# An eight-core kernel of attention and feed-forward layers: context loads and projections first, the norm weights in one later table, and sixteen matmuls over zeros at the head of TensorE's program

## The chip, the cores and the metric

The kernel runs on all 8 cores of one Trainium2 chip. Each core works on 4 of the 32 sequences (256 tokens of 256 features) with its own copy of all weights; the cores exchange nothing. The metric is the device time of the slowest core, in microseconds (us). Three runs of the kernel before gave 192.69, 194.42 and 194.89 us; the median is 194.42 us. The profile is of one execution.

## The reference, cut to what matters

```python
def _L0_xattn_ref(x, h_ctx_kv, wq, wk, wv, wo, wk_ctx, wv_ctx, q_norm_w, k_norm_w):
    q = (x @ wq).reshape(B, L, 16, 128)
    k = (x @ wk).reshape(B, L, 4, 128)
    v = (x @ wv).reshape(B, L, 4, 128)
    q = rms_norm(q, q_norm_w); k = rms_norm(k, k_norm_w)
    k_ctx = rms_norm((h_ctx_kv @ wk_ctx).reshape(B, T, 4, 128), k_norm_w)
    v_ctx = (h_ctx_kv @ wv_ctx).reshape(B, T, 4, 128)
    q = q * cos + rotate_half(q) * sin
    k = k * cos + rotate_half(k) * sin
    # softmax over [context keys, own keys under a causal mask], then @ wo

x = x + _L0_xattn_ref(_layernorm(x), ctx, ...)       # the change is in this part
x = x + _L0_ffn_ref(_layernorm(x), factors, bias)
x = x + _L1_xattn_ref(_layernorm(x), ctx, seg_id, ...)
x = x + _L1_ffn_ref(_layernorm(x), ...)
```

## The kernel before

The instruction lists of the five engines are written out by hand, one after the other, and joined by semaphores. An engine runs its list in order, so whatever stands behind a waiting instruction waits too.

**Tiles.** The 256 tokens are 2 tiles (t) of 128. The keys and queries of layer 0 are made in 12 chunks (`CHUNKS`): "c" is context keys, "s" own keys, "q" the queries of four heads. A chunk is 128 tokens by 512 columns and fills one PSUM bank. Before the change the order is c0, s0, q00, q01, q02, c1, s1, q03, q10 to q13, in two banks `q_ps` by turns.

**The way of a chunk.** `project` (TensorE) multiplies. For "c" it is 2 float32 matmuls of 512 columns (L1319); each of them stands in the trace as 2 records. For "s" and "q" it is 6 fp32r matmuls (`matmul3`, L111 to L113) of a high and a low half of both sides. `square` (ScalarE, L571) squares with a sum for each head, `mean_squares` (VectorE, L946) scales the sums, `chunk_rms` (GpSimd, L354) takes the power -1/2, `chunk_norm` (VectorE, L974) multiplies into `qn`, which frees the bank. "s" and "q" are then rotated by `rope` (VectorE, L983 to L985) and `rope_add` (GpSimd, L362), and `transpose_chunk` (TensorE, L1360) and `transposed_out` (ScalarE) bring them into the layout for the scores. `rms_tables` (GpSimd, L338 to L340) makes the cosine and sine tables with the norm weights in them. It stands ahead of the first `chunk_rms` in GpSimd's list.

**Halves of the weights.** The raw weights are cast to a high half and subtracted for a low half: `key_high` and `query_high` (ScalarE, L519, for wk, wq0, wq1), `query_high` on VectorE (L961, for wq2, wq3), and `key_low` and `query_low` (VectorE, L940).

**x.** `norm_stats`, `norm_x` (VectorE), `transpose_x` (TensorE, L1374), `x_high` (ScalarE, L526), `x_low` (VectorE, L936).

**Loads.** SyncE (SP) issues x, ctxT, wk_ctx, wk, wq0, wv_ctx, wv, wq1 to wq3, wo, and then the small late tables, all on one queue (q1). ScalarE issues four on its own queue (q10): `first` (identity, masks, cosine and sine tables), q_norm_w and k_norm_w, each spread over the 128 partitions by a broadcast read of one row of 512 bytes, and k_norm_w once more as one value to a partition (`kw_d`). All 4 together release `rms_tables`.

**The marks used below.** `project` of s0 is the first fp32r matmul at L111. `rope_keys2` on VectorE (L1043) comes after the first seven chunks but for two steps of s1; its first instruction is used as the mark of how far a core is at the end of the head.

## Time and profile before

| what | value |
|---|---|
| runs of the kernel (slowest core) | 192.69, 194.42, 194.89 us, median 194.42 |
| profiled execution, span of its slowest core (3) | 192.2 us |
| spans of the eight cores in it | 186.3 to 192.2 us |
| TensorE matmul busy | 156.0 us (81%) |
| VectorE busy | 123.0 us (64%) |
| ScalarE busy | 102.4 us (53%) |
| GpSimd busy | 94.2 us (49%) |

The span runs from the first to the last instruction of a core. The own time of the profiled execution is not listed apart from its span; the lowest of the three runs is 0.5 us above that span, and the median 2.2 us. Busy shares are means over stages that differ: in the first 13 us TensorE does almost nothing, in the last 60 it hardly rests.

### The profile page before, as it was taken

How to read it: one execution, taken by the hardware profiler on the slowest of the kernel's cores; microseconds unless marked ns; L12 is line 12 of the kernel's file. 1: busy time of each engine (PE TensorE's matmuls, PEld its weight loads, DVE VectorE, ACT ScalarE, POOL GpSimd, SP SyncE). 2: the span in 40 equal slices, each digit the busy share in tenths (PEclk: the TensorE clock that was granted, in tenths of full speed). 3: DMA queues.
4: the chain of work that ended last, by engine and by line, in shares of the span. 5: the costliest groups of instructions: out<-in, count | busy, mean ns of one | idle time of the engine just before them, and what ended most of it. 6: DMA issues, size and time to landing. Idle time of an engine off the chain costs nothing. (4 is left out here: it accounts for less than half of the span.)

```text
span 192.2 us, 3356 instructions; the slowest of 8 cores (186.3 to 192.2 us)
## 1 busy us (share of the span) xinstructions
PE 156.0 (81%) x1122; PEld 120.9 (63%) x1122; DVE 123.0 (64%) x254; ACT 102.4 (53%) x308; POOL 94.2 (49%) x93
## 2 busy tenths in 40 slices
PE   0226997796896993996998997399899999999994
PEld 0112574383875872687887965187677777777793
DVE  0703689899699899664853588704865571547761
ACT  2105787997686482337869548106385425416330
POOL 1206436665768967796569798703622250022000
PEclk9999999999999997599999999759999999999999
DMA  5769999229941241343800060000000000000001
GB/s 159 99 131 345 300 320 260 82 75 352 332 173 43 70 113 47 94 189 129 349 2 3 0 218 3 0 2 0 0 3 0 3 0 0 3 2 0 3 1 54
DMA packets 10896, 19.03 MB, mean 99 GB/s; under 512 B 1200, under 2 KB 7664, under 8 KB 10496
## 3 DMA queue, kind: packets, MB, share of 16 engines
q1 hardware_dynamic: 10304, 18.39, 29.9%
q10 hardware_dynamic: 576, 0.43, 1.6%
q8 instruction: 9, 0.15, 0.3%
q14 instruction: 7, 0.06, 0.1%
HBM read 18.56 MB, written 0.26 MB: 98 GB/s over the span
## 5 line engine op out<-in xcount | busy, mean ns | idle before, releaser
L374 POOL TENSOR_TENSOR prob<-prob,s_inv 128x512 f32<-128x512 f32 x16 | 17.0, 1063 | 35.4 <-DVE s_inv L1018 29.4
L354 POOL TENSOR_TENSOR rs<-ms,minus_half 128x4 f32<-128x4 f32 x12 | 15.4, 1281 | 9.9 <-DVE ms L946 9.4
L362 POOL TENSOR_TENSOR qr<-qc,qs 128x512 f32<-128x512 f32 x10 | 13.4, 1336 | 6.0 <-DVE qs L985 6.0
L607 ACT ACTIVATE prob<-s_ps,s_bias 128x128 f32<-128x128 f32 x32 | 11.4, 373 | 6.2 <-DVE s_bias L994 6.2
L620 ACT ACTIVATE probT<-t_ps 128x512 f32<-128x512 f32 x16 | 9.5, 596 | 8.3 <-PE t_ps L1401 8.2
L571 ACT ACTIVATE sq<-q_ps 128x128 f32<-128x128 f32 x48 | 12.6, 285 | 1.0 <-PE q_ps L113 1.0
L1413 PE MATMUL o_ps<-probT,vals 128*128 128x256 f32 x32 | 9.3, 418 | 3.1 <-DVE att_lo L1024 3.1
L398 POOL TENSOR_TENSOR qf<-qc,qs 128x256 f32<-128x256 f32 x8 | 6.1, 765 | 9.8 <-DVE qs L1085 9.7
L1374 PE MATMUL n_ps<-first,xn 128*128 128x128 f32 x10 | 2.5, 343 | 10.3 <-DVE xn L924 10.3
L417 POOL TENSOR_TENSOR wg_lo<-wg_raw,wg_hi 128x512 fp32r<-128x512 f32 x8 | 10.1, 1278 | 0.5 <-ACT wg_hi L731 0.5
L571 ACT ACTIVATION_READ_ACCUMULATOR sq<-q_ps 128x1 f32 x48 | 10.4, 217 | 0.0
L974 DVE TENSOR_TENSOR qn<-q_ps,rs 128x512 f32<-128x512 f32 x12 | 8.2, 683 | 3.3 <-POOL rs L354 1.9
L111 PE MATMUL out_ps<-wo_hi,att_lo 128*128 128x256 f32 x32 | 10.1, 317 | 0.0
L1388 PE MATMUL s_ps<-keysT,qT 128*128 128x128 f32 x64 | 8.6, 277 | 1.9 <-ACT prob L607 1.9
L1401 PE MATMUL t_ps<-first,prob 128*128 128x128 f32 x64 | 9.9, 277 | 0.3
L614 ACT ACTIVATE prob<-sq 128x512 f32<-128x512 f32 x8 | 5.1, 632 | 9.4 <-DVE sq L1010 9.2
L1319 PE MATMUL q_ps<-wkc,cT 128*128 128x512 f32 x8 | 5.6, 844 | 5.4 <-DMA wkc<-in_wk_ctx 4.8
L1572 PE MATMUL out_ps<-wn,att 128*128 128x256 f32 x32 | 9.5, 449 | 0.3 <-ACT att L633 0.3
L983 DVE TENSOR_TENSOR qc<-qn,cos_w 128x512 f32<-128x512 f32 x10 | 8.5, 852 | 1.7 <-POOL qr L362 1.7
L1388 PEld LDWEIGHTS s_ps<-keysT,qT 128*128 128x128 f32 x64 | 7.9, 191 | 2.7 <-issue 2.5
L381 POOL TENSOR_TENSOR fsum<-fsum,fac 128x512 f32<-128x512 f32 x7 | 9.3, 1330 | 0.2 <-POOL fsum L381 0.2
L112 PE MATMUL out_ps<-wo_lo,att_hi 128*128 128x256 f32 x32 | 9.3, 291 | 0.0
(252 smaller groups left out, 494.7 us busy)
## 6 DMA issues: line engine op xcount, KB each, us to landing
mla_v<-in_mla_v SPq DMA_DIRECT2D x1, 2560.0 KB, 14.6
wq_raw<-in_wq SPq DMA_DIRECT2D x4, 512.0 KB, 12.1
wo_raw<-in_wo SPq DMA_DIRECT2D x4, 512.0 KB, 14.1
fac<-in_factors SPq DMA_DIRECT2D x7, 256.0 KB, 2.8
mla_q<-in_mla_q SPq DMA_DIRECT2D x1, 1280.0 KB, 7.7
mod_w<-in_mod_w SPq DMA_DIRECT2D x1, 1024.0 KB, 5.0
wg_raw<-in_w_inT SPq DMA_DIRECT2D x1, 1024.0 KB, 6.0
wg_raw<-in_w_upT SPq DMA_DIRECT2D x1, 1024.0 KB, 8.1
```

What stands on the lines that cost most here:

```text
L111: pe.matmul(out, ll, rh, start=start, stop=False, skip_group_check=True)
L112: pe.matmul(out, lh, rl, start=False, stop=False, skip_group_check=True)
L354: pool.tensor_tensor(rs[:, j % 2], ms[:, j % 2], minus_half[:, 0:G], ALU.pow).then_inc(s["rs_done"], 1)
L362: pool.tensor_tensor(qr[:, n % 2], qc[:], qs[:], ALU.add).then_inc(s["radd_done"], 1)
L374: pool.tensor_tensor(p, p, along(s_inv[:, v % 2, 0:blocks], 2, 512 // blocks), ALU.mult).then_inc(s["pn_done"], 1)
L417: pool.tensor_tensor(wg_lo[:, row, cols], wg_raw[:, row, cols], wg_hi[:, row, cols].bitcast(F32), ALU.subtract).then_inc(s["wglo_done"], 1)
L571: last = act.activation(sq[:, g], q_ps[j % 2][:, g * HD:(g + 1) * HD], ACT.Square, accum_out=ss[:, j % 2, g:g + 1])
L607: last = act.activation(prob[:, b, k * P:(k + 1) * P], s_ps[:, k * P:(k + 1) * P], ACT.Exp, bias=s_bias[:, b, k:k + 1], scale=SCALE0, accu ...
L620: act.activation(probT[:, v % 2], t_ps[:], ACT.Copy).then_inc(s["pt_done"], 1)
L1388: pe.matmul(s_ps[:, k * P:(k + 1) * P], qT[:, b, q, 2 * h:2 * h + 2].rearrange("p h t -> p (h t)"), keysT[:, SPT * t + q, g], start=k == 0 ...
L1401: last = pe.transpose(t_ps[:, k * P:(k + 1) * P], prob[:, v % 2, k * P:(k + 1) * P], ident[:])
L1572: last = pe.matmul(out_ps[:, t * D:(t + 1) * D], att[:, k], wn[:, PAIRS * half + k], start=half == 0 and k == 0, stop=half == 1 and k == P ...
```

## The change

- SP's queue: x goes out of it; ctxT is first, wk_ctx is cut into two loads of 256 KB with a semaphore each, wv_ctx comes third, then wk, wq0, the new `first`, wv and the rest as before. ScalarE's queue: x and the identity only.
- The new `first` is one load of 128 rows of 705 floats (361 KB): masks, cosine and sine, both norm weights tiled over the partitions by the host, and `kw_d`. The three loads of norm weights are gone.
- TensorE's list: `warm_array` (16 fp32r matmuls of 256 columns over the zeros in `modT`), then `project_context` (both c chunks), then the transposes of x, the two context values, and s0, q00 and so on. The order of chunks is c0, c1, s0, q00, q01, q02, s1, ...; chunk 2 goes to the bank `n_ps`.
- ScalarE: `key_high` ahead of `x_high`; the casts of wq0 and wq1 go to VectorE. VectorE: these two casts (the one of wq1 ahead of the first `chunk_norm`), `masks` later, other places for `value_low`, `query_high(3)`, `segment_mask` and `mean_squares(7)`. GpSimd: the first rotation's add goes, one for chunk 5 comes, `chunk_rms(7)` ahead of `rope_keys2`.

```diff
-CHUNKS = [("c", 0, 0), ("s", 0, 0), ("q", 0, 0), ("q", 0, 1), ("q", 0, 2), ("c", 1, 0), ("s", 1, 0),
+CHUNKS = [("c", 0, 0), ("c", 1, 0), ("s", 0, 0), ("q", 0, 0), ("q", 0, 1), ("q", 0, 2), ("s", 1, 0),
...
+        def chunk_bank(j):
+            return n_ps[:] if j == 2 else q_ps[j % 2 if j < 2 else (j + 1) % 2]
...
-            sp.dma_start(xres[:], dram["x"].rearrange("(t p) d -> p t d", p=P)).then_inc(s["x_in"], 16)
             weights(cT[:], "ctxT", s["ctx_in"])
-            weights(wkc[:], "wk_ctx", s["ctx_in"])
+            for c in range(CK):
+                sp.dma_start(wkc[:, c], dram["wk_ctx"][c * P:(c + 1) * P, :]).then_inc(s[f"kc_in{c}"], 16)
+            weights(wvc[:], "wv_ctx", s["vc_in"])
             weights(wks_raw[:], "wk", s["ks_in"])
...
             query_weights(0)
-            weights(wvc[:], "wv_ctx", s["vc_in"])
+            sp.dma_start(first[:], dram["first"]).then_inc(s["tables_in"], 16)
             weights(wvs_raw[:], "wv", s["vs_in"])
...
-                pool.wait_ge(s["ident_in"], 16)
-                pool.wait_ge(s["tables_in"], 3 * 16)
+                pool.wait_ge(s["tables_in"], 16)
...
-            rope_add(1)
...
+            rope_add(5)
+            chunk_rms(7)
             rope_keys2()
-            chunk_rms(7)
...
         def _(act):
-            act.dma_start(first[:], dram["first"]).then_inc(s["ident_in"], 16)
-            act.dma_start(norm_w[:, 0], dram["q_norm_w"].partition_broadcast(P)).then_inc(s["tables_in"], 16)
-            act.dma_start(norm_w[:, 1], dram["k_norm_w"].partition_broadcast(P)).then_inc(s["tables_in"], 16)
-            act.dma_start(kw_d[:], dram["k_norm_w"].rearrange("(p a) -> p a", a=1)).then_inc(s["tables_in"], 16)
+            act.dma_start(xres[:], dram["x"].rearrange("(t p) d -> p t d", p=P)).then_inc(s["x_in"], 16)
+            act.dma_start(ident[:], dram["ident"]).then_inc(s["ident_in"], 16)
...
+            key_high()
             x_high(0, 0)
             x_high(0, 1)
-            key_high()
-            query_high(0)
             square(0)
             square(1)
+            values_out(0)
             value_high()
-            query_high(1)
-            values_out(0)
...
             norm_stats(0, 0)
             norm_stats(0, 1)
             norm_x(0, 0)
-            masks()
             norm_x(0, 1)
             x_low(0, 0)
             x_low(0, 1)
             key_low()
+            query_high(0)
             query_low(0)
             mean_squares(0)
             mean_squares(1)
+            query_high(1)
             chunk_norm(0)
+            query_low(1)
+            chunk_norm(1)
             value_low()
-            chunk_norm(1)
-            query_low(1)
-            rope(1)
             mean_squares(2)
             query_high(2)
-            query_high(3)
+            chunk_norm(2)
             query_low(2)
-            chunk_norm(2)
             mean_squares(3)
             rope(2)
             chunk_norm(3)
-            query_low(3)
+            masks()
             mean_squares(4)
             rope(3)
             chunk_norm(4)
-            segment_mask()
+            query_high(3)
             mean_squares(5)
             rope(4)
+            query_low(3)
             chunk_norm(5)
             mean_squares(6)
+            rope(5)
             max0(0)
+            chunk_norm(6)
+            segment_mask()
             rope_query_weights()
-            chunk_norm(6)
+            mean_squares(7)
             rope_keys2()
-            mean_squares(7)
             rope(6)
...
+                if j >= 3:
+                    pe.wait_ge(s["qn_done"], j - 2 if j < 5 else j - 1)
...
+            def warm_array():
+                pe.wait_ge(s["halves_done"], 1)
+                for _ in range(16):
+                    pe.matmul(n_ps[:, 0:TOK], modT[:, 0:P], modT[:], start=True, stop=True, skip_group_check=True)
+
+            def project_context():
+                pe.wait_ge(s["ctx_in"], 16)
+                for c in range(CK):
+                    pe.wait_ge(s[f"kc_in{c}"], 16)
+                    for t in range(TT):
+                        last = pe.matmul(q_ps[t], cT[:, c, t * P:(t + 1) * P], wkc[:, c], start=c == 0, stop=c == CK - 1)
+                        if c == CK - 1:
+                            last.then_inc(s["chunk_ready"], 1)
...
+            warm_array()
+            project_context()
             transpose_x(0, 0)
             transpose_x(0, 1)
-            project(0)
-            project(1)
             values(0)
             values(1)
             project(2)
+            project(3)
             transpose_chunk(0)
-            project(3)
             values(2)
             transpose_chunk(1)
+            project(4)
+            transpose_chunk(2)
             values(3)
-            project(4)
             project(5)
             fold_key_weights()
-            transpose_chunk(2)
+            transpose_chunk(3)
             project(6)
             scores0(0)
             keys2()
-            transpose_chunk(3)
+            transpose_chunk(4)
             project(7)
-            transpose_chunk(4)
             project(8)
...
-    for n in ("wq", "wk", "wv", "wo", "wk_ctx", "wv_ctx", "q_norm_w", "k_norm_w"):
+    for n in ("wq", "wk", "wv", "wo", "wk_ctx", "wv_ctx"):
...
+    nw = [np.asarray(inputs[f"L0_xattn_{n}_norm_w"]) for n in ("q", "k")]
+    a.update(ident=c["ident"],
+             first=np.concatenate([c["masks"], c["cos_t"], c["sin_t"]] + [np.tile(w, (P, 1)) for w in nw] + [nw[1][:, None]], 1),
```

## Rows read from the trace of the kernel before

**Rows 1.** Spans of three of the eight cores, and mean granted TensorE clock

```profile
core 3: 192.2 us, clock 0.964
...
core 6: 186.9 us, clock 0.973
core 7: 191.5 us, clock 0.973
```

**Rows 2.** Windows of core 3, its head: us, busy time by engine, PEclk, DMA, GB/s

```profile
0.00:5.00 5.00, 0.00 (x0) 0.00 (x0) 0.34 (x2) 1.28 (x1) 0.73 (x5) 1.00 0.52 158
5.00:9.00 4.00, 1.32 (x4) 0.58 (x4) 3.06 (x12) 0.67 (x2) 1.24 (x2) 1.00 0.73 83
9.00:13.40 4.40, 0.00 (x0) 0.00 (x0) 0.42 (x1) 0.10 (x1) 0.00 (x0) 1.00 0.67 131
13.40:17.20 3.80, 3.66 (x4) 1.18 (x4) 0.00 (x0) 0.80 (x1) 1.28 (x4) 1.00 0.91 317
17.20:23.20 6.00, 4.34 (x13) 2.56 (x14) 3.84 (x6) 4.43 (x19) 3.72 (x5) 1.00 0.98 296
```

**Rows 3.** Timeline of core 3, its head: start us, us, what

```profile
7.16 0.66 PE L1374 MATMUL n_ps<-first,xn 128*128 128x128 f32 x2 [7.16 <-DVE xn L924]
...
13.44 3.66 PE L1319 MATMUL q_ps<-wkc,cT 128*128 128x512 f32 x4 [4.77 <-DMA wkc<-in_wk_ctx]
...
15.92 0.45 POOL L338 TENSOR_TENSOR cos_w<-first,norm_w 128x128 f32<-128x128 f32 x1 [8.50 <-DMA kw_d<-in_k_norm_w]
...
17.49 1.23 DVE L940 TENSOR_TENSOR wks_lo<-wks_raw,wks_hi 128x1024 fp32r<-128x1024 f32 x1 [7.93 <-ACT wks_hi L519]
...
18.86 0.47 PE L111 MATMUL q_ps<-wks_hi,xT_lo 128*128 128x512 f32 x1 [1.76 <-DVE wks_lo L940]
...
20.33 1.88 PE L1339 MATMUL s_ps<-wvc,cT 128*128 128x512 f32 x4
...
23.25 1.06 ACT L519 ACTIVATE wq_hi<-wq_raw 128x1024 fp32r<-128x1024 f32 x1 [0.63 <-DMA wq_raw<-in_wq]
...
28.19 1.28 DVE L961 CAST wq_hi<-wq_raw 128x1024 fp32r<-128x1024 f32 x2
```

**Rows 4.** DMA issues of core 3: KB each, us from issue to landing

```profile
wkc<-in_wk_ctx SPq DMA_DIRECT2D x1, 512.0 KB, 11.7
...
xres<-in_x SPq DMA_DIRECT2D x1, 256.0 KB, 4.3
...
norm_w<-in_k_norm_w ACTq DMA_DIRECT2D x1, 64.0 KB, 11.4
```

**Rows 5.** DMA queues of core 3 from 4 to 6.5 us: packets, MB, share

```profile
q1 hardware_dynamic: 278, 0.27, 46.3%
q10 hardware_dynamic: 133, 0.08, 36.9%
```

**Rows 6.** Core 6: window 9.00 to 13.40, and the timeline where s0 starts

```profile
9.00:13.40 4.40, 3.22 (x4) 1.17 (x4) 0.38 (x1) 0.95 (x1) 1.34 (x4) 1.00 0.90 288
...
14.99 0.47 PE L111 MATMUL q_ps<-wks_hi,xT_lo 128*128 128x512 f32 x1 [1.03 <-DVE wks_lo L940]
```

**Rows 7.** Timelines of cores 3, 6 and 7 at the start of `rope_keys2`

```profile
45.17 0.27 DVE L1043 TENSOR_TENSOR kv2c<-n_ps,late 128x128 f32<-128x128 f32 x1
...
42.09 0.28 DVE L1043 TENSOR_TENSOR kv2c<-n_ps,late 128x128 f32<-128x128 f32 x1
...
46.52 0.28 DVE L1043 TENSOR_TENSOR kv2c<-n_ps,late 128x128 f32<-128x128 f32 x1
```

**Rows 8.** Window of core 3 from the end of `key_low` to `rope_keys2`

```profile
18.72:45.17 26.45, 22.91 (x101) 15.47 (x101) 22.28 (x44) 22.96 (x90) 13.86 (x12) 1.00 0.72 219
```

**Rows 9.** Core 3, window 75 to 83 and two matmuls in it, of 256 columns

```profile
75.00:83.00 8.00, 7.16 (x33) 5.22 (x34) 4.71 (x10) 2.73 (x11) 5.86 (x5) 0.58 0.47 145
...
80.52 0.41 PE L111 MATMUL out_ps<-wo_hi,att_lo 128*128 128x256 f32 x1
80.74 0.41 PE L112 MATMUL out_ps<-wo_lo,att_hi 128*128 128x256 f32 x1
```

More of the change, by code:

```diff
@@ L184, in program @@
         g_sb = sb("g_sb", [P, CK, RA])
-        first = sb("first", [P, 2 * P + SEQ + 2 * HD])
-        ident, raw_mask = columns(first, 0, [P]), columns(first, P, [P + SEQ])
-        cos_t, sin_t = columns(first, 2 * P + SEQ, [HD]), columns(first, 2 * P + SEQ + HD, [HD])
+        ident = sb("ident", [P, P])
+        first = sb("first", [P, P + SEQ + 4 * HD + 1])
+        raw_mask, norm_w = columns(first, 0, [P + SEQ]), columns(first, P + SEQ + 2 * HD, [2, HD])
+        cos_t, sin_t = columns(first, P + SEQ, [HD]), columns(first, P + SEQ + HD, [HD])
+        kw_d = columns(first, P + SEQ + 4 * HD, [1])
         ident_b = sb("ident_b", [P, P], BF16)
@@ L550, in value_high @@
                 weight_high("vs_in", 16, wvs_hi[:], wvs_raw[:], "vshi_done")
-            def query_high(g):
-                weight_high(f"wq_in{g}", 16, wq_hi[:, g], wq_raw[:, g], "wqhi_done")
             def out_high(g):
@@ L570, in square @@
                 for g in range(G):
-                    last = act.activation(sq[:, g], q_ps[j % 2][:, g * HD:(g + 1) * HD], ACT.Square, accum_out=ss[:, j % 2, g:g + 1])
+                    last = act.activation(sq[:, g], chunk_bank(j)[:, g * HD:(g + 1) * HD], ACT.Square, accum_out=ss[:, j % 2, g:g + 1])
                 last.then_inc(s["sq_done"], 1)
@@ L1144, in masks @@
                 dve.wait_ge(s["ident_in"], 16)
+                dve.wait_ge(s["tables_in"], 16)
                 dve.tensor_copy(mask_rows[:], raw_mask[:, 0:P])
@@ L1312, in project @@
                 kind, t, g = CHUNKS[j]
-                if j >= 2:
-                    pe.wait_ge(s["qn_done"], j - 1)
-                if kind == "c":
-                    pe.wait_ge(s["ctx_in"], 32)
-                    for c in range(CK):
-                        last = pe.matmul(q_ps[j % 2], cT[:, c, t * P:(t + 1) * P], wkc[:, c], start=c == 0, stop=c == CK - 1)
-                else:
-                    pe.wait_ge(of("xlo_done", t), 1)
-                    if kind == "s":
-                        pe.wait_ge(s["kslo_done"], 1)
-                        hi, lo = wks_hi, wks_lo
-                    else:
-                        pe.wait_ge(s["wqlo_done"], g + 1)
-                        hi, lo = wq_hi[:, g], wq_lo[:, g]
-                    for c in range(CK):
-                        last = matmul3(pe, q_ps[j % 2], (xT_hi[:, c, t], xT_lo[:, c, t]), (hi[:, c], lo[:, c]), c == 0, c == CK - 1)
-                last.then_inc(s["chunk_ready"], 1)
+                if j >= 3:
+                    pe.wait_ge(s["qn_done"], j - 2 if j < 5 else j - 1)
+                pe.wait_ge(of("xlo_done", t), 1)
+                if kind == "s":
+                    pe.wait_ge(s["kslo_done"], 1)
+                    hi, lo = wks_hi, wks_lo
+                else:
+                    pe.wait_ge(s["wqlo_done"], g + 1)
+                    hi, lo = wq_hi[:, g], wq_lo[:, g]
+                for c in range(CK):
+                    last = matmul3(pe, chunk_bank(j), (xT_hi[:, c, t], xT_lo[:, c, t]), (hi[:, c], lo[:, c]), c == 0, c == CK - 1)
+                last.then_inc(s["chunk_ready"], 1)
+            def warm_array():
[4 more added lines that the diff above has]
+                pe.wait_ge(s["ctx_in"], 16)
+                for c in range(CK):
+                    pe.wait_ge(s[f"kc_in{c}"], 16)
[3 more added lines that the diff above has]
+                            last.then_inc(s["chunk_ready"], 1)
             def values(n):
@@ L1910, in layout @@
                 same_head=c["same_head"], small=np.concatenate([norms, c["quarter"]], 1))
-    a.update(first=np.concatenate([c["ident"], c["masks"], c["cos_t"], c["sin_t"]], 1),
+    nw = [np.asarray(inputs[f"L0_xattn_{n}_norm_w"]) for n in ("q", "k")]
+    a.update(ident=c["ident"],
+             first=np.concatenate([c["masks"], c["cos_t"], c["sin_t"]] + [np.tile(w, (P, 1)) for w in nw] + [nw[1][:, None]], 1),
              late=np.concatenate([late[n] for n in LATE], 1),
```

43 lines of the change are left out of this document (20 added, 23 removed).

## The prediction, made before the kernel was built

> **What bounds the kernel now.** I read the spans of the cores first [rows 1]. The metric is the slowest core: cores 3 and 7 end near 192, core 6 at 186.9 us, with clocks that are nearly alike. So 5 us separate cores that run one program, and the question is where they part.
>
> The windows of core 3 [rows 2] show it. TensorE works 1.3 us in the first 13.4, and the DMA moves 158 GB/s up to 5 us, then 83, then 131, and only from 13.4 us on about 300, with its engines busy 0.73 and 0.67 in the slow part: loads are queued, and little comes. The timeline [rows 3] says what waits: `project(c0)` for wk_ctx until 13.44, the wk halves until 17.49, s0 therefore until 18.86, the norm tables on GpSimd for `kw_d` until 15.92. Core 6 moves 288 GB/s already from 9 us on, and starts s0 at 14.99 [rows 6]. At `rope_keys2` cores 6, 3 and 7 stand at 42.09, 45.17 and 46.52 [rows 7]. From there to the end they take 186.9 - 42.1 = 144.8, 192.2 - 45.2 = 147.0 and 191.5 - 46.5 = 145.0 us. What the head loses is thus carried to the end nearly whole: 3.87 us later at s0 is 3.08 later at the mark, and the end is 5.3 later. I take a shift of the mark as a shift of the span, one to one.
>
> After `key_low` core 3 needs 26.45 us to the mark, of which VectorE is busy 22.28 [rows 8]. VectorE bounds this stretch, with 4.2 us of idle.
>
> **Part 1: the loads.** Removed are the two broadcast reads and `kw_d`. In the slow part ScalarE's queue takes 36.9% of 16 engines for 133 packets and 0.08 MB, 0.369 x 16 x 2.5 us / 133 = 111 ns for each small packet; SP's takes 46.3% for 278 packets, 67 ns each, of 1 KB [rows 5]. k_norm_w, issued within the first 2 us, lands 11.4 us later [rows 4], at about 13, which is when the rate recovers. The packets alone (256 x 111 ns / 16 = 1.8 us of all engines) don't explain 8 us; that many reads of one row hold up the engines behind them is my inference, and the step I am least sure of. Bounds: nothing is gained in rate (the slow part has another cause), or the rate is 300 GB/s from 3 us on [rows 2]. I take the second, being nearest to what every core shows once these loads are down.
>
> Then: x (256 KB), ctxT (256), identity (64) land at about 5.3, as x did in company of as many bytes (first on its queue, 4.3 us from issue on core 3) [rows 4]. At 0.30 MB/us the halves of wk_ctx land at 6.2 and 7.0, wv_ctx 8.7, wk 10.4, wq0 12.1, `first` 13.3, wv 15.0, wq1 16.7. Before, wq1 (the 4.1st MB) was down only at 23.25 [rows 3], when the windows add up to 4.7 MB: a load ends some 0.6 MB late, 1.9 us, since others run beside it. For wq1 I take 17.9. One more DMA issue on SP and a longer `first` are in these bytes.
>
> The Trainium skill (DMA: Bandwidth & Descriptors, section Bandwidth) speaks against cutting a load: it advises batches of 1 MiB or more for 75% of peak. Here loads of 256 KB among others of 512 KB stand in a queue that is never empty, so I give the cut no price; by that rule the halves would land a little later, and the sum would lose some tenths.
>
> **Part 2: the warm array.** Before, the 4 records of `project(c0)` take 3.66 us, while the same shape for `values` takes 1.88 from 20.33 on [rows 3]: the first at 1.2 GHz, after TensorE had stood still for 4.8 us, the second at 2.4, although the granted clock reads 1.00 in both. Matmuls of 256 columns start 0.21 us apart at 1.2 GHz [rows 9]. So the 16 take 16 x 0.21 = 3.4 us, from 1.2 us (the memset of `modT` is done) to about 4.7: beside the first loads, on no path. They cost nothing. `project_context` has 8 records: 2 x 1.88 = 3.8 us at 2.4 GHz, 2 x 3.66 = 7.3 at 1.2. Bounds 3.8 and 7.3; I take 4.6, mostly fast, as 3.66 us of slow work were enough before s0 [rows 3].
>
> The Trainium skill (TensorE: Matmul & The Clock Gate, Part 1) says the same in general, that the default state is throttled and activity releases it, at a moment that varies from run to run. By it the context costs 3.8 in one run and more in another; that no clock change is listed in the head leaves only the durations to show it.
>
> **Part 3: the lists.** TensorE: context 6.2 to 10.8, transposes of x by 11.7 (0.66 for two at 1.2 GHz [rows 3], less at 2.4), both context values 3.8, so s0 can start at 15.5. ScalarE: `key_high` needs wk (10.4) and ends at 11.5, x's halves follow by 12.4; VectorE: `x_low` by 13.0, `key_low` 1.23 by 14.3. So the key path is ready at 14.3 where core 3 had 18.72. Moving x behind the context costs nothing as long as wk comes this late; if the context ran at 1.2 GHz, it costs 2.7 us here.
>
> VectorE's list from there to the mark: the old 22.28 us, plus two casts (1.28 for the pair [rows 3]), `masks` 0.6 (three short casts that stood in idle time before) and one `mean_squares` 0.2, in all 24.4. ScalarE loses two casts of 1.06, which hides nothing on VectorE. Four rotations stand in the stretch before and after. Of the 24.4, 2.85 stand ahead of the first `chunk_norm` (two casts 1.28, `query_low(0)` 1.23, two `mean_squares` 0.34), and 21.5 behind.
>
> New wait: `query_high(1)` stands ahead of `chunk_norm(0)` and needs wq1. Behind it are the norm that frees `q_ps[0]`, and so q00 on TensorE, and the whole chain. With wq1 at 17.9 the cast ends at 18.6. The norm's other needs are earlier: `first` at 13.3 plus 3.0 for the six table products (15.92 to 18.89 before), then 1.0 for the power, 17.3. So the mark is 18.6 + 21.5 + idle. The idle of 4.2 shrinks, as the casts and low halves now stand between the steps of a chunk; I take 1.5 (bounds 0 and 4.2). **Mark: 41.6**, against 45.17 on core 3, 46.52 on core 7, 42.09 on core 6.
>
> Sum on the profiled execution: core 3 45.17 - 41.6 = 3.6 us less, span 192.2 - 3.6 = 188.6; core 7 ends at 41.6 + 145.0 = 186.6, so core 3's kind still decides. The median of the runs is 2.2 us above the profiled span, the lowest 0.5; I subtract the same 3.6 from the median: 194.4 - 3.6 = **190.8 us**.
>
> **The rivals.**
>
> *A, on the other side: VectorE stands at the cast of wq1.* If the slow part of the DMA isn't due to the broadcasts, wq1 lands at about 23.2 as before, for the bytes ahead of it are the same 4 MB. The cast ends at 23.9, and the mark is 23.9 + 21.5 + 1.5 = 46.9: 1.7 us later, 196.1 us. Before, only `query_high(1)` on ScalarE stood there, and `chunk_norm(0)` ran at 21.8. It decides once wq1 lands after 45.2 - 21.5 - 1.5 - 0.7 = 21.5 us. For it: 64 KB broadcasts are few bytes, and all eight cores load at once. Against: the recovery comes with the landing of k_norm_w, and core 6 recovers earlier.
>
> *B: the zeros don't raise the clock, or it falls again before the context.* Context until 13.5, x's low halves 16.0, `key_low` 17.2, cast of wq1 17.2 + 2.9 = 20.1; the mark 20.1 + 21.5 + 1.0 = 42.6 to 43.2, some 2.3 us less than before: 192.1. For it: the wait between 4.7 and 6.2. Against: it is short beside the 4.8 us of [rows 3].
>
> *C: the head gains, and later stages give it back.* Core 3 needs 147.0 us after the mark, the others 145; it has a stretch at a granted clock of 0.58 from 75 to 83 us [rows 9], in which its matmuls take twice as long, after TensorE stood waiting. Where such stretches fall hangs on timing; one more of 8 us at 0.58, TensorE busy, costs up to 8 x 0.42 = 3.4 us, a shift that fits badly about 2. Then the gain is 1 to 2 us: 193.1.
>
> **How the numbers follow.** The forecast 0.58, A 0.14, B 0.12, C 0.16. A measurement here tells about 1% from no change, 1.94 us. Faster by over 1% (under 192.5): nearly all of the forecast (0.55), half of B (0.07), a little of C (0.04): 0.66. Slower by over 1% (over 196.4): under half of A and a bad run of C: 0.10. Within 1%: 0.24. Range: the best case has the mark at 14.3 + 24.4 = 38.7, 6.5 us less, 187.9; the upper end takes in A's 196.1 nearly: 187.5 to 195.8. The forecast's own range is 188.4 to 192.4.
>
> **What the changed profile would show.** DMA at 300 GB/s from 3 us on, wk down by 10 to 12 and wq1 by 18 us; at 5 to 9 us still 83 GB/s would make part 1 wrong. Context matmuls of 3.8 us for 8 records: part 2 right; 7.3: B. s0 starting at 15 to 16 us on all cores, and `rope_keys2` at 40.5 to 43. An idle VectorE ahead of `query_high(1)` beyond 20 us shows A. Spans of the eight cores within 3 us of each other instead of 5.9; if the mark is earlier and the end is not, C.

## The result and the profile after

The changed kernel takes 195.5 us (median of 20 runs) against 194.56 us for the kernel before (20 runs on the same chips). The ratio is 1.0069 with a 95% interval of 1.0038 to 1.01: slower by 0.7%, where 190.8 us had been forecast. The time lies inside the range, on the other side of no change. Some executions of every kernel are some per cent slower, most of them with a lower clock on some of the cores; every ratio here leaves such executions out, and so isn't the quotient of the two medians over all runs.

Spans of the cores in the profiled execution of the changed kernel (its own time 195.29 us, its slowest core 6):

```profile
core 0: 188.3 us, clock 0.955
...
core 3: 190.1 us, clock 0.937
...
core 6: 193.5 us, clock 0.947
core 7: 189.3 us, clock 0.946
```

Core 3 ends 2.1 us earlier than before and core 6 is 6.6 us later [rows 1]: a single core doesn't stand for the eight here. The clocks are lower: the mean of the eight fell from 0.97 to 0.95.

Windows of the head, cores 3 and 6 of the changed kernel (us, busy time by engine, PEclk, DMA share, GB/s):

```profile
5.00:9.00 4.00, 2.31 (x6) 1.14 (x7) 1.91 (x8) 0.00 (x0) 1.24 (x2) 1.00 0.86 237
9.00:13.40 4.40, 4.40 (x15) 2.20 (x14) 0.53 (x2) 1.89 (x6) 0.00 (x0) 1.00 1.00 359
...
17.20:23.20 6.00, 2.96 (x8) 2.27 (x9) 4.54 (x7) 2.40 (x11) 3.24 (x5) 0.61 0.96 279
...
5.00:9.00 4.00, 1.30 (x3) 0.81 (x3) 1.99 (x8) 0.00 (x0) 1.24 (x2) 1.00 0.96 255
9.00:13.40 4.40, 4.40 (x6) 1.71 (x6) 0.27 (x1) 0.00 (x0) 0.00 (x0) 1.00 1.03 357
```

The three lines up to 23.20 are core 3's, the last two are core 6's. The slow part of the DMA is gone: 237 and 359 GB/s where core 3 had 83 and 131 [rows 2]. But the last window of core 3 has a granted clock of 0.61. TensorE's timelines show why. First core 3, then core 6:

```profile
1.22 3.76 PE L1331 MATMUL n_ps<-modT 128*128 128x256 f32 x16 [1.22 <-DVE modT L900]
6.70 3.67 PE L1339 MATMUL q_ps<-wkc,cT 128*128 128x512 f32 x8 [1.72 <-DMA wkc<-in_wk_ctx]
...
14.91 0.47 PE L111 MATMUL n_ps<-wks_hi,xT_lo 128*128 128x512 f32 x1 [0.67 <-DVE wks_lo L937]
...
20.25 0.79 PE L111 MATMUL q_ps<-wq_hi,xT_lo 128*128 128x512 f32 x1 [3.70 <-DVE qn L971]
20.84 0.63 PE L112 MATMUL q_ps<-wq_lo,xT_hi 128*128 128x512 f32 x1
...
1.22 3.78 PE L1331 MATMUL n_ps<-modT 128*128 128x256 f32 x16 [1.22 <-DVE modT L900]
7.70 6.47 PE L1339 MATMUL q_ps<-wkc,cT 128*128 128x512 f32 x8 [2.70 <-DMA wkc<-in_wk_ctx]
...
18.21 0.47 PE L111 MATMUL n_ps<-wks_hi,xT_lo 128*128 128x512 f32 x1 [0.17 <-DVE wks_lo L937]
...
23.55 0.80 PE L111 MATMUL q_ps<-wq_hi,xT_lo 128*128 128x512 f32 x1 [3.71 <-DVE qn L971]
```

Read three things. The zeros ran nearly as costed (3.76 us, forecast 3.4). The context's 8 records took 3.67 us on core 3, which stood 1.72 us before them, and 6.47 on core 6, which stood 2.70. On core 6 most of them ran at the slow clock; the context also starts a microsecond later there, and x's transposes stand behind it, so s0 starts at 18.21, later than before (14.99 [rows 6]). Of the eight cores two run the context fast (4.00 us on core 0, 3.67 on core 3), the other six take 5.25 to 6.67. And both cores stand 3.7 us ahead of q00, for the first `chunk_norm`, since c0 and c1 hold both banks; the matmuls behind it take 0.63 us, not 0.40.

TensorE's waits on core 3 from 10 to 60 us (us in total, times, longest):

```profile
PE q_ps L111 <- DVE qn L971: 5.1, 2, 3.7
PE n_ps L1460 <- POOL kv L395: 4.3, 1, 4.3
PE qT_ps L1370 <- POOL qr L366: 1.6, 2, 1.4
```

The second, at `transpose_keys2`, is 4.3 us on every core. Its window on core 3, 43 to 50 us, has a granted clock of 0.70 and the one behind it 0.81 (the rows stand with *fill_wait* below). The kernel before waits 1.7 us there and has 1.00 in both windows:

```profile
PE n_ps L1450 <- POOL kv L391: 1.7, 1, 1.7
...
43.00:50.00 7.00, 4.47 (x26) 3.17 (x25) 5.64 (x15) 4.84 (x26) 5.04 (x4) 1.00 1.05 334
50.00:57.00 7.00, 6.54 (x50) 5.58 (x49) 6.42 (x12) 6.28 (x27) 4.31 (x5) 1.00 0.69 268
```

VectorE on core 3 from the end of `key_low` to the mark, its waits there, and the mark's row:

```profile
14.76:43.68 28.92, 24.80 (x51) 0.88 0.80 249
...
DVE qn L971 <- POOL rs L358: 2.8, 4, 1.5
DVE ms L943 <- ACT sq L570: 1.0, 1, 1.0
...
43.68 0.28 DVE L1040 TENSOR_TENSOR kv2c<-n_ps,late 128x128 f32<-128x128 f32 x1
```

24.80 us of work against 22.28 [rows 8], and 4.1 us of idle, as much as before.

On core 3 VectorE didn't wait for wq1. On core 0 it did, behind `query_low(0)` and the mean squares:

```profile
19.84 0.69 DVE L958 CAST wq_hi<-wq_raw 128x1024 fp32r<-128x1024 f32 x1 [2.63 <-DMA wq_raw<-in_wq]
20.45 0.68 DVE L971 TENSOR_TENSOR qn<-q_ps,rs 128x512 f32<-128x512 f32 x1
```

Core 7 waits 2.3 us there, cores 2, 4 and 6 wait 1.0, 0.5 and 0.2.

The table below is worked out from such rows on all eight cores of each profile: means over the cores, in us. "Stretch" is VectorE from the start of `key_low` to the mark, as busy + idle. Each row is one execution; the mean span of the eight cores scatters by 0.4 to 0.9 us (standard deviation) between executions of most of these kernels, so differences of some tenths between rows say little.

```
                key_low  s0     mark    stretch        ratio of the times
before          15.98   17.43   44.43   23.78 + 4.66   1
changed         14.97   16.64   45.80   25.87 + 4.95   1.0069
loads_alone     12.94   14.32   41.27   23.82 + 4.51   0.9771
warm_alone      12.62   13.99   41.14   23.87 + 4.66   0.9833
order_kept      13.32   14.70   42.77   24.37 + 5.07   0.9857
values_ahead    13.40   16.01   42.90   24.86 + 4.63   0.9890
casts_back      14.56   16.15   45.23   24.74 + 5.93   0.9988
x_first         13.25   16.99   44.93   25.76 + 5.92   1.0023
x_casts_norm    13.29   17.29   44.73   24.35 + 7.09   1.0032
values_behind   13.42   15.05   45.07   24.46 + 7.20   1.0016
all_back        13.32   14.90   42.61*  21.89 + 7.40   0.9970
```

(*: the mark stands earlier in VectorE's list there.)

From the mark to the end of the span the kernel before needs 144.8 us on the mean and the changed one 145.1. So on the mean of the cores nearly all of the loss is there at the mark: it comes 1.4 us later, the end 1.7.

### The profile page after: what moved, and what is told of

Same layout as the page of the kernel before. It is cut to its first block and busy times, and to the rows that moved or that the text cites. A ratio compares the mean times of both kernels' runs of the same rounds, so it can differ in the third digit from the quotient of the medians.

```text
span 193.5 us, 3385 instructions; the slowest of 8 cores (188.3 to 193.5 us)
## 1 busy us (share of the span) xinstructions
PE 162.5 (84%) x1138; PEld 128.1 (66%) x1138; DVE 124.0 (64%) x256; ACT 99.8 (52%) x306; POOL 96.1 (50%) x93
## 5 line engine op out<-in xcount | busy, mean ns | idle before, releaser
L366 POOL TENSOR_TENSOR qr<-qc,qs 128x512 f32<-128x512 f32 x10 | 14.3, 1435 | 2.5 <-DVE qs L982 2.5
L570 ACT ACTIVATE sq<-q_ps 128x128 f32<-128x128 f32 x44 | 11.6, 290 | 5.7 <-PE q_ps L113 5.6
L111 PE MATMUL q_ps<-wq_hi,xT_lo 128*128 128x512 f32 x16 | 8.0, 498 | 5.1 <-DVE qn L971 5.1
L1423 PE MATMUL o_ps<-probT,vals 128*128 128x256 f32 x32 | 8.4, 384 | 3.1 <-DVE att_lo L1021 3.1
L1398 PE MATMUL s_ps<-keysT,qT 128*128 128x128 f32 x64 | 9.6, 297 | 0.9 <-ACT prob L606 0.8
L1411 PE MATMUL t_ps<-ident,prob 128*128 128x128 f32 x64 | 9.8, 276 | 0.3
L1398 PEld LDWEIGHTS s_ps<-keysT,qT 128*128 128x128 f32 x64 | 8.7, 209 | 1.9 <-issue 1.3
L570 ACT ACTIVATION_READ_ACCUMULATOR sq<-q_ps 128x1 f32 x44 | 9.7, 222 | 0.0
L113 PE MATMUL out_ps<-wo_hi,att_hi 128*128 128x256 f32 x32 | 9.3, 292 | 0.0
L351 POOL TENSOR_TENSOR rstd<-var,minus_half 128x1 f32<-128x1 f32 x8 | 4.6, 569 | 9.5 <-DVE var L917 9.4
```

What stands on the lines that cost most here:

```text
L111: pe.matmul(out, ll, rh, start=start, stop=False, skip_group_check=True)
L113: return pe.matmul(out, lh, rh, start=False, stop=stop, skip_group_check=True)
L366: pool.tensor_tensor(qr[:, n % 2], qc[:], qs[:], ALU.add).then_inc(s["radd_done"], 1)
L570: last = act.activation(sq[:, g], chunk_bank(j)[:, g * HD:(g + 1) * HD], ACT.Square, accum_out=ss[:, j % 2, g:g + 1])
L1398: pe.matmul(s_ps[:, k * P:(k + 1) * P], qT[:, b, q, 2 * h:2 * h + 2].rearrange("p h t -> p (h t)"), keysT[:, SPT * t + q, g], start=k == 0 ...
L1411: last = pe.transpose(t_ps[:, k * P:(k + 1) * P], prob[:, v % 2, k * P:(k + 1) * P], ident[:])
```

## The experiments

Intervals are of the ratio to the kernel before. The fills and the array multiply zeros into banks that the next real matmul overwrites.

**First: the two waits, and the loads.** *keys_early*: on the changed kernel, `keys2_out`, `rope_keys2` (VectorE, GpSimd) sooner.

```diff
+            keys2_out()
             transposed_out(4)
             square(7)
             exp0(0)
-            keys2_out()
...
             chunk_norm(6)
+            rope_keys2()
             segment_mask()
```

> The changed kernel with three moves: ScalarE copies the layer-1 keys out of PSUM (keys2_out) ahead of transposed_out(4), square(7) and exp0(0); VectorE does rope_keys2 directly after chunk_norm(6), ahead of segment_mask; GpSimd adds it ahead of chunk_rms(7). Theory W (the head's gain is lost where TensorE stands 4.3 us at the transpose of these keys and its clock then falls to half from 45 to 55 us): the wait before that transpose falls from 4.3 to under 1.5 us, the granted clock of 45 to 55 us is 1.00, and the time falls by 3 to 5 us against the changed kernel, to a ratio of 0.98 to 0.99 against the kernel before. Rival N (the time is lost at the first chunk norm, and what comes later is slack): the wait goes, the time stays within 0.5% of the changed kernel's 1.007.

Measured 0.995 (0.9895 to 1.0005), a gain of 1.2% on the changed kernel, less than expected. The wait of 4.3 us is gone on all cores, and TensorE stands 3.5 to 4.1 us at the next place, with a granted clock of 0.67 from 45 to 55 us on core 3, not 1.00; core 3:

```profile
PE t_ps L1411 <- POOL prob L378: 3.5, 1, 3.5
```

*norm_early*: GpSimd's tables behind its first two powers, VectorE's mean squares and norm ahead of the casts.

```diff
-            rms_tables()
             chunk_rms(0)
             chunk_rms(1)
+            rms_tables()
...
+            mean_squares(0)
+            mean_squares(1)
             query_high(0)
             query_low(0)
-            mean_squares(0)
-            mean_squares(1)
-            query_high(1)
             chunk_norm(0)
+            query_high(1)
```

> The changed kernel with GpSimd's table products behind its first two powers (chunk_rms 0 and 1), and on VectorE the two mean_squares ahead of the casts of wq0 and chunk_norm(0) ahead of the cast of wq1. Theory N: chunk_norm(0) comes 2 to 3 us earlier (19.5 to 22.8 us in the changed kernel), TensorE's wait of 3.7 us for it shrinks to 1 to 2, the clock stays at 1.00 from 20 to 25, and the time falls by 2 to 3 us, ratio 0.995. Theory W: the head is earlier, but the wait at the transpose of the layer-1 keys grows by what the head gains, and the ratio stays at 1.00 to 1.01.

Measured 1.0003 (0.9969 to 1.0037), 0.7% faster than the changed kernel, with intervals that only just don't overlap. The first norm's wait fell from between 2.1 and 4.5 us to between 0.6 and 1.6; the 4.3 us stayed. *both_orders* has the edits of both kernels.

> The changed kernel with the moves of keys_early and norm_early together. Each alone gave 1.2% and 0.7% over the changed kernel; with the wait at the layer-1 keys gone, the earlier first norms can be kept. If both losses are separate they add: ratio 0.985 to 0.99. If the gain moves on to a third wait (55 us and later), the ratio stays near 0.995.

Measured 0.9966 (0.9926 to 1.0005), no more than keys_early alone.

*fill_wait*: TensorE works over zeros instead of standing.

```diff
             project(8)
+            fill_wait()      # 32 matmuls of 256 columns over zeros
             transpose_keys2()
```

> The changed kernel with 32 more matmuls of 256 columns over zeros (into a bank that is free there) ahead of the transpose of the layer-1 keys: at 2.4 GHz they take 32 x 0.12 = 3.8 us, less than the wait of 4.3 us. This leaves the wait and takes away only the fall of the clock behind it. If the lowered clock is what costs (stretch 45 to 55 us at 0.58 to 0.85, some 5 us of slow work), the clock there is 1.00 and the time falls by 1.5 to 3 us. If the wait itself is what costs, the time falls by under 0.7 us.

Measured 0.9936 (0.9897 to 0.9975): 1.3% faster than the changed kernel by work that computes nothing. Core 3, 43 to 57 us, the changed kernel and this one:

```profile
43.00:50.00 7.00, 2.85 (x14) 2.88 (x15) 5.99 (x14) 3.32 (x13) 5.39 (x4) 0.70 0.78 253
50.00:57.00 7.00, 7.00 (x46) 6.35 (x46) 5.20 (x11) 3.84 (x20) 3.47 (x3) 0.81 0.00 0
```

```profile
43.00:50.00 7.00, 6.58 (x62) 6.39 (x60) 5.98 (x14) 3.58 (x13) 5.39 (x4) 1.00 0.75 245
50.00:57.00 7.00, 7.00 (x52) 6.23 (x52) 6.93 (x15) 5.43 (x24) 4.97 (x5) 1.00 0.01 2
```

The clock stays at 1.00 and VectorE does 6.93 us of work in the second window instead of 5.20. On the other cores the granted clock from 43 to 57 us is 0.76 to 0.88 in the changed kernel and 1.00 in this one. The wait is still there and only the zeros fill it, so the slow clock behind it, and not the wait as such, was what this place cost.

*loads_alone*: the kernel before with the norm weights and `kw_d` as columns of its one table; the two broadcasts and the 4-byte load are gone, no list is touched.

```diff
-        first = sb("first", [P, 2 * P + SEQ + 2 * HD])
+        first = sb("first", [P, 2 * P + SEQ + 4 * HD + 1])
...
-            act.dma_start(norm_w[:, 0], dram["q_norm_w"].partition_broadcast(P))
-            act.dma_start(norm_w[:, 1], dram["k_norm_w"].partition_broadcast(P))
-            act.dma_start(kw_d[:], dram["k_norm_w"].rearrange("(p a) -> p a", a=1))
```

> The kernel before with only its loads changed: both norm weights and kw_d are columns of the one table on ScalarE's queue, the two broadcast reads and kw_d are gone; all lists and the order of all other loads are as before. If the broadcast reads cause the slow part of the DMA, it moves over 250 GB/s from 5 to 13 us (83 and 131 before), s0 starts at 13 to 14.5 us on all cores (15.0 to 19.6 before), and as the time between s0 and the mark is unchanged (27 us), the time falls by 3 to 5 us, ratio 0.975 to 0.985. If later stages eat any gain in the head, or the DMA stays slow, the ratio is 0.995 to 1.005.

Measured **0.9771** (0.9736 to 0.9806), 190.01 us. Its head on core 3:

```profile
5.00:9.00 4.00, 0.00 (x0) 0.00 (x0) 1.11 (x5) 0.00 (x0) 0.23 (x1) 1.00 0.91 245
9.00:13.40 4.40, 3.15 (x7) 1.78 (x8) 2.56 (x10) 1.83 (x3) 3.01 (x8) 1.00 1.00 372
```

**Then: which load, and the array.** *kwd_stays* gives loads_alone `kw_d` back as a load of its own.

> As loads_alone (ratio 0.977), but kw_d is again a load of its own, 128 values of 4 bytes, second on ScalarE's queue; only the two broadcast reads are gone. If the broadcasts of one row were what slowed the DMA, nothing changes: over 230 GB/s from 5 to 9 us, ratio 0.975 to 0.98. If the 4-byte load was it, the slow part comes back (under 150 GB/s from 5 to 9 us) and the ratio is over 0.99.

Measured 0.985 (0.974 to 0.9959), from only two executions. On core 3 and four others the rates stay high (core 3: 276 and 242 GB/s). On cores 1, 2 and 7 they don't from 5 to 9 us, 174 to 181 GB/s where loads_alone has at least 230 on every core. Core 2, which is the slowest of this kernel:

```profile
5.00:9.00 4.00, 0.00 (x0) 0.00 (x0) 1.48 (x7) 0.00 (x0) 0.56 (x1) 1.00 0.64 181
9.00:13.40 4.40, 1.69 (x5) 0.95 (x6) 2.12 (x7) 0.77 (x2) 2.67 (x7) 1.00 0.99 344
```

So the two broadcasts made most of the slow part, and the load of 4-byte values seems to have a share of it on some cores. One execution doesn't settle how much, and the interval takes in loads_alone as well as a loss of most of its gain.

*warm_alone* is loads_alone with the array, *no_array* the changed kernel without it (`warm_array()` out of TensorE's list).

> loads_alone with the 16 matmuls over zeros at the head of TensorE's list, all else as there. Theory: from their end at 4.9 us TensorE stands again until x at 9 us, so the clock is down again and the context chunk still takes 3.6 us for 4 records: ratio as loads_alone, 0.975 to 0.98. If the array helps, those 4 records take 1.9 us, and the time falls by up to 1 us (s0 is held by the halves of wk in any case). If it harms (a fall of the clock in 15 to 30 us, as in the changed kernel), the ratio rises to 0.985 or more.

> The changed kernel without its 16 matmuls over zeros. The 8 records of the context take 7.3 us in place of 3.7 to 6.7, s0 comes later by 1 to 3 us where these ended at 12 to 14 us. If the array pays for itself the time rises by 0.5 to 2 us against the changed kernel (ratio 1.01 to 1.018). If the clock falls of 20 to 30 us come from having it up so early, they go, and the time stays or falls (ratio 1.00 to 1.007).

Measured 0.9833 (0.9757 to 0.991) and 1.0091 (1.0033 to 1.0148): on neither side can the array be told from nothing. The context's 8 records take 5.06 to 6.49 us without the array, not the 7.3 expected, and 5.6 on the mean of the cores against 5.4 with it. In warm_alone core 3 stands 5.0 us behind it, and the context runs slow:

```profile
1.22 3.78 PE L1331 MATMUL n_ps<-modT 128*128 128x256 f32 x16 [1.22 <-DVE modT L898]
10.02 0.66 PE L1375 MATMUL n_ps<-first,xn 128*128 128x128 f32 x2 [5.02 <-DVE xn L919]
...
11.46 3.62 PE L1314 MATMUL q_ps<-wkc,cT 128*128 128x512 f32 x4
```

**Third: undo the lists step by step.** *casts_back*: ScalarE casts wq0 and wq1 again.

```diff
+            query_high(0)
             square(0)
             square(1)
+            query_high(1)
             values_out(0)
```

> The changed kernel with the two casts of the halves of wq back on ScalarE (ahead of square(0) and behind square(1)), nothing else. If VectorE's added work (25.87 us busy from key_low to the mark on the mean of the cores, against 23.78 before) is what pushes the mark out, the busy time falls by 1.3 to 1.7 us, the mark comes 1 to 1.7 us earlier, and the ratio to the kernel before is 0.997 to 1.00. If the waits of TensorE on the first norms and the slow clock behind them set it, VectorE only idles more and the ratio stays at 1.005 to 1.01.

Measured 0.9988 (0.9952 to 1.0025), 0.8% faster than the changed kernel, outside its interval: where the casts stand matters. The way there isn't the expected one. VectorE's busy time fell by 1.1 us, but its idle rose by 1.0, and the mark came only 0.6 earlier, of which 0.4 is there at `key_low`.

*x_first*: the transposes of x ahead of `project_context()`, `x_high` ahead of `key_high`.

> The changed kernel with the transposes of x ahead of the context's projections on TensorE, and VectorE's x_high and the rest of x ahead of the context's high parts, as in the kernel before; loads, table, casts and the 16 matmuls stay as changed. If the context first is what keeps the first addition 2.3 us behind the kernel that has the loads alone (16.6 against 14.3 us), key_low starts at about 13 us and the first addition comes 1 to 2 us earlier, and the ratio is about 1.00. If the order at the head doesn't matter, both stay within 0.5 us and the ratio at 1.007.

Measured 1.0023 (0.9944 to 1.0102), from three executions, not to be told from the changed kernel. `key_low` came 1.7 us earlier, as expected, and s0 did not (16.99): TensorE's list now held it up, as the next kernel shows too.

*x_casts_norm*: all three (x_first, casts_back, norm_early).

> x_first, casts_back and norm_early in one kernel: what is left of the change is its loads, its table, the array of zeros and where the context's norm stands. If the head's order, the casts and the first norms are together the loss of 3 per cent against loads_alone (0.977), this comes to 0.975 to 0.985 of the kernel before. If something else in the changed order costs it, the wait at the transposes of the keys above all, the ratio stays at 0.99 or above.

Measured 1.0032 (0.9982 to 1.0082): a clear miss, and no more than each of casts_back and norm_early gave alone. Core 3's TensorE:

```profile
7.99 5.29 PE L1342 MATMUL q_ps<-wkc,cT 128*128 128x512 f32 x8
13.12 1.88 PE L1352 MATMUL s_ps<-wvc,cT 128*128 128x512 f32 x4
14.84 1.88 PE L1352 MATMUL o_ps<-wvc,cT 128*128 128x512 f32 x4
16.16 0.79 PE L111 MATMUL n_ps<-wks_hi,xT_lo 128*128 128x512 f32 x1
```

8.2 us of context work (7.99 to 16.16) stand ahead of s0, whose last operand was ready at 14.35, when `key_low` ended. My theory that the head's order, the casts and the first norms are together the loss fell here.

**Last: the loads' order, the values, the place of c1.** *order_kept*: the array and all loads as changed, the lists of the kernel before (only `masks` later on VectorE).

> The 16 matmuls over zeros and every load as in the changed kernel (queues, order, wk_ctx in two, the one later table), with the five engines' lists of the kernel before; VectorE's masks stand behind the second mean_squares, since their table comes later. If the changed lists are the loss, this stays near loads_alone and warm_alone: first addition at 14 to 15 us, ratio 0.975 to 0.985. If the new order of the loads is the loss, the ratio is 0.99 to 1.00.

Measured 0.9857 (0.9793 to 0.9921). So most of the loss is in the lists: the changed kernel is 2.1% slower than this one. *values_ahead* adds one step of theirs to it:

```diff
+            values(0)
+            values(1)
             project(1)
-            values(0)
-            values(1)
```

> order_kept with the two context values (8 records, 3.8 us at 2.4 GHz) ahead of s0 on TensorE, one step of the changed list alone. If context work ahead of s0 is what costs, s0 is 2 to 3.5 us later than in order_kept, the 3.8 us of work are gone from the place where TensorE has nothing else while the first norm is made, and the ratio rises by 0.008 to 0.015. If the head has slack there, the ratio stays within 0.003 of order_kept.

Measured 0.989 (0.9831 to 0.9949): s0 1.3 us later, but the mark only 0.1. This step isn't the loss. *values_behind* takes the same step off x_casts_norm.

> x_casts_norm (1.003) with the two context values behind s0 on TensorE instead of ahead of it. If the context work ahead of s0 holds it back, s0 starts at 14 to 15.5 us instead of 17.3, the wait of 1.6 us for the first norm is filled, and the ratio falls to 0.985 to 0.995. If the chain of ScalarE, VectorE and GpSimd is what is late, s0 moves and the mark and the ratio don't (1.00).

Measured 1.0016 (0.9974 to 1.0058): s0 2.2 us earlier, the mark 0.3 later. The expectation missed, and its rival held: s0 moves, the rest doesn't. *all_back* adds the steps of keys_early.

> values_behind with the steps of keys_early as well, so that of the changed lists only the order of the chunks (c1 second instead of sixth) and what hangs on it are left. If the steps tried so far are together the loss, the ratio is 0.975 to 0.985. If the place of c1 is the rest of it, the ratio stays at 0.985 to 0.995: c1's chain of norm, transposes and keys then stands ahead of four query chunks, and its 4 records of matmul are missing where TensorE waits.

Measured 0.997 (0.9928 to 1.0012), above both expected ranges. The kernel isn't as close to order_kept as the expectation has it. Beside c1 as the second chunk instead of the sixth, with its bank, its norm and its transposes, some moves of the changed lists stand that c1 doesn't force: `value_high` behind the first copy of values, `value_low` behind the second norm, the halves of wq3 and `out_high` later, `masks` and `segment_mask` at other places, and `project(7)` behind the next transpose. Core 3 from 10 to 60 us: order_kept first, then values_behind, then all_back.

```profile
PE n_ps L1455 <- POOL kv L391: 1.7, 1, 1.7
PE qT_ps L1365 <- POOL qr L362: 1.7, 1, 1.7
PE n_ps L1477 <- DVE wqa_lo L1064: 1.6, 1, 1.6
```

```profile
PE n_ps L1463 <- POOL kv L395: 4.3, 1, 4.3
```

```profile
PE t_ps L1414 <- POOL prob L378: 4.1, 1, 4.1
PE t_ps L111 <- DVE wvs_lo L942: 2.4, 1, 2.4
```

In order_kept no wait is longer than 1.7 us there and the clock is 1.00 from 43 to 57 us. In every kernel with c1 second but fill_wait, core 3 has one wait of 3.5 to 4.3 us left wherever the tried steps are put, and 0.65 and 0.67 follow it in all_back (50 to 60 us). The second line of all_back is a wait for `value_low`, one of the moves that c1 doesn't force.

**A faster version.** *loads_fill*: loads_alone with 24 matmuls over zeros in each of two late waits.

```diff
             fold_values(2)
+            fill_wait(2, 24)
             attend0(2)
...
             attend2(0)
+            fill_wait(8, 24)
             transpose_x(2, 1)
```

> loads_alone with 24 matmuls over zeros put into each of two waits of TensorE in the later part, ahead of the low attention of batch 0's third block (3.1 us, the granted clock is 0.58 to 0.74 until 80 us) and ahead of the transposes of x of the second pass (3.0 us at 117 to 120 us, clock 0.66 behind it). If the clock that falls behind these waits costs time, it is 1.00 at 73 to 80 and at 120 to 125 us, and the kernel is 1 to 3 us faster than loads_alone (ratio 0.962 to 0.972). If the stretches behind the waits are bound by the other engines, the clock rises and the ratio stays at 0.977.

Measured **0.9684** (0.962 to 0.9748), 188.53 us, the fastest kernel here, 3.2% under the kernel before; against loads_alone the intervals overlap by a thousandth. Core 3 from 73 to 80 us, loads_alone and then loads_fill:

```profile
73.00:80.00 7.00, 7.00 (x40) 5.21 (x39) 3.87 (x7) 2.73 (x9) 5.70 (x5) 0.65 0.52 163
```

```profile
73.00:80.00 7.00, 6.67 (x50) 5.25 (x48) 4.91 (x11) 3.35 (x12) 4.75 (x5) 1.00 0.49 166
```

Behind the second filled wait, from 120 to 125 us, core 3's granted clock is 1.00 where loads_alone has 0.77. The mean clock of the eight cores is 0.996 against 0.976.

## Why the prediction was wrong

The sum was mark = first norm 18.6 + VectorE's work 21.5 + idle 1.5 = 41.6, against 45.17. The same three terms, measured on the mean of the eight cores (one execution each; the first norm is the start of `chunk_norm(0)`, work and idle are VectorE's from there to the mark):

```
                 first norm   work   idle   mark
forecast         18.6         21.5   1.5    41.6
changed          20.88        21.54  3.37   45.80
before           21.11        21.09  2.23   44.43
order_kept       19.48        20.91  2.38   42.77
loads_alone      18.09        21.15  2.03   41.27
```

The work was right. Two terms failed: the first norm comes 2.3 us later than forecast, and the idle behind it is 1.9 us longer. Together they are the 4.2 us by which the mark misses. Another 0.7 us comes from measuring the gain against core 3, whose mark of 45.17 is later than the mean of 44.43. The time misses by 4.7 us.

**What bounds the kernel: half right.** The head's delay is carried to the end: loads_alone has its mark 3.2 us earlier and its mean span 3.8 us shorter (185.4 against 189.2), and the changed kernel 1.4 and 1.7 us later. That VectorE alone bounds the stretch to the mark is not borne out: casts_back took 1.1 us of work from it, and 1.0 us more of idle came in its place.

**Part 1, the loads: the cause right, their times too early.** The step that I was least sure of, that the broadcasts hold up the other loads, is borne out by loads_alone and, for most of the slow part, by kwd_stays; alone it is worth more than was forecast for the whole. The rate wasn't 300 GB/s from 3 us on: core 3 has 164 up to 5 us, 237 up to 9, and 359 only from there. wk was down by 11.51 us on core 3 (`key_high` starts then; 10.4 forecast). The context starts at 7.4 us on the mean (6.2 forecast), and `first` is down at 15.7 (13.3 forecast), which is when the tables start on all eight cores. For wq1 the working gives 16.7 plus the delay of 1.9, 18.6, and takes 17.9 without a reason; on core 3 it was down by its cast at 17.08, on cores 0 and 7 at 19.8 and 20.0, on cores 2, 4 and 6 at 20.2 to 20.7. **Rival A** came in part: VectorE stood at that cast on five cores, for 0.2 to 2.6 us, and three of them show the sign that was named for it, idle beyond 20 us, though none the 21.5 from which it was to decide.

The cut of wk_ctx, the new queue of x and the new place of `first` were not tried apart. Together with the array they separate order_kept from loads_alone by 0.9%, with intervals that overlap. In order_kept the first norm comes 1.4 us later than in loads_alone, and the tables start at 15.6 instead of 9.0, as the new `first` stands seventh in its queue; this was not tried by itself either.

**Part 2, the array: its cost right, its effect wrong.** I took 4.6 us for the context, "mostly fast"; it took 3.67 to 6.67, 5.4 on the mean. The clock is up behind the array and is down again on most cores after the wait for wk_ctx, which I had called short. This is rival B on part of the cores. B left a gain of 2.3 us of the forecast's 3.6, so its price was 1.3, and s0 at 16.64 on the mean instead of 15.5 is 1.1 of that: it doesn't explain the loss.

**Part 3, the first norm and VectorE's idle: the terms that failed.** The norm was to run when the cast of wq1 ended, since its other needs, the tables and the power on GpSimd, would be met by 17.3. On six of the eight cores it was the power that ended last. The tables started at 15.7 on the mean instead of 13.3 and took 3.9 us instead of 3.0 (4.7 on core 3), so the power began at 19.6. On cores 0 and 7 it was wq1. The idle was taken down from 4.2 us to 1.5, "as the casts and low halves now stand between the steps of a chunk"; it came to 3.4 on the mean. On core 3 it is 4.1, near the bound of 4.2 that I had written beside it, if the 1.5 us for the power ahead of the norm are counted in. Work added to the engine that was taken to bound the stretch was thought to fill its gaps. But the gaps were waits for other engines' steps of the same chain, and they stayed. Putting the failed terms right one at a time doesn't give the gain back: norm_early has its first norm at 18.4, as forecast, and its mark is only 0.9 us earlier, as the stretch behind the norm grew by 1.6 (0.9 by work that was moved behind it, 0.7 by idle). Which chain bounds that stretch was not found.

**The new wait was priced at the wrong engine.** I followed what the lists make VectorE wait for, and never wrote down TensorE's waits. Two of the changed lists' waits are there: 2.1 to 4.5 us for the first norm, and 4.3 at `transpose_keys2` against 1.7 before. The first is made longer by GpSimd's six table products (13.77 to 18.46 on core 3). Rows of the changed kernel's core 3, first VectorE, then GpSimd:

```profile
13.55 1.21 DVE L937 TENSOR_TENSOR wks_lo<-wks_raw,wks_hi 128x1024 fp32r<-128x1024 f32 x1
...
17.08 0.96 DVE L958 CAST wq_hi<-wq_raw 128x1024 fp32r<-128x1024 f32 x1
...
13.77 1.31 POOL L342 TENSOR_TENSOR cos_w<-first 128x128 f32<-128x128 f32 x1 [6.71 <-DMA first<-in_first]
...
17.04 0.45 POOL L342 TENSOR_TENSOR cos_w<-first 128x128 f32<-128x128 f32 x1
```

The same product took 0.45 us with VectorE idle [rows 3]. It took 1.31 when it started behind `key_low`, whose two inputs are both in SBUF. The other one started just ahead of the cast and took its 0.45, and there the cast was the longer one, 0.96 us against 0.64 [rows 3]. The Trainium skill (SBUF — State Buffer, section SBUF: two separate sides) says that GpSimd shares one pair of ports with VectorE, when that has two inputs in SBUF or runs in a mode that uses both of its port pairs, and that whichever starts first has the pair for its whole instruction while the other waits; these rows agree. What the first wait is worth isn't clear: norm_early brings 0.7% alone and nothing on top of keys_early. The second, with the clock behind it, is worth about 1.3% (fill_wait).

**Rival C, given 0.16, is not what happened**, though its mechanism turned up. C wanted an earlier mark and an end that isn't; the mark is later, and the time behind it is the same within 0.4 us. But stretches at the slow clock behind a standing TensorE did come, at 20 to 25 and at 45 to 55 us, made by the new lists' own waits. I had written that mechanism for later stages and asked of it only whether a stretch shifts badly, not whether the new order makes one. None of the rivals had the lists themselves as the loss.

**The whole**: the loads without a touch on the lists give 2.3%. The new order of the loads with the array takes about 0.9% of it, not clear of noise, and the lists take 2.1% more (1.0069 / 0.9857 = 1.021), which is clear. Three single steps give back part of that from the changed kernel: the place of the keys' steps 1.2%, the casts on ScalarE 0.8%, the earlier first norm 0.7%. They don't add, as x_casts_norm and both_orders show: each wait that is removed shows the next. With all tried steps taken back 1.1% is left (all_back against order_kept, 0.997 against 0.9857, whose intervals are apart by less than a thousandth). That is c1's place together with the moves named there. Which of these matters (its bank, its share of VectorE's list, the matmuls missing later, or a move such as that of `value_low`) stays open; so does the exact size of each piece, since most differ by less than their intervals.

## What to carry to other kernels

Before a list is reordered, write down for each engine what it will wait for, TensorE's waits above all: where such a wait grew from 1.7 to 4.3 us, the clock behind it fell, and filling the wait with zeros brought 1.3% though the wait itself stayed. Idle time of the busiest engine is not room for more work until the profile shows that its waits don't hang on the same chain. Price a change on all cores: the one core that this forecast was worked out for ended 2.1 us earlier, while the mean of the eight ended 1.7 us later. Try the cheap part of a bundled change alone: here the table of norm weights was worth more than the whole, with three lines of loads removed and no list touched.

## What the runs showed of the hardware

Three loads of the norm weights go with a slow DMA at the start: two broadcast reads of one row of 512 bytes to 128 partitions, 64 KB each, and one load of 4 bytes to a partition. With them cores 1, 3, 4 and 7 moved 81 to 141 GB/s from 5 to 13.4 us, the other four 148 to 173 up to 9 us and 223 to 297 from there. With the same values in one table all eight moved 230 to 263 up to 9 us and 205 to 393 from there (loads_alone). With only the 4-byte load back, five cores moved 253 to 277 from 5 to 9 us and three 174 to 181 (kwd_stays). The packets alone did not explain that in the prediction, and what in these loads holds up the others is open.

A granted clock of 1.00 in the first 13.4 us doesn't show that TensorE ran fast: it stands beside 3.67 us for the 8 records on core 3 and beside 6.47 on core 6, and core 4 has 0.50 beside 6.67. There the durations tell the clock. Later, the profile's clock and the durations agree (0.63 us against 0.40 for the same matmul, at 0.61 from 17.2 to 23.2 us on core 3). And zeros do as well as data for keeping the clock up: 32 matmuls over zeros in a wait of 4.3 us left the windows at 1.00 on all eight cores.
